# The causal mask of the first query tile: from a matmul on TensorE to a fused add-and-maximum on VectorE

## The edit

The mask matmul (identity times the table) is issued for tile 1 alone. For tile 0, the single reduction of a 128x512 unit becomes two instructions, one a head, of 128x256 each: scores plus table, written back into the bank, with the row maximum accumulated on the way.

```diff
+LOWEST = -3.0e38
@@ scores
-                    nc.tensor.matmul(to[:, k * n:(k + 1) * n], qs[0:96, PER_KV * g + j, tile * P:(tile + 1) * P], ks[0:96, g, 0:n],
-                                     start=True, stop=True, skip_group_check=True)
-                    last = nc.tensor.matmul(to[:, (k + 1) * n - 2 * P:(k + 1) * n], ident, causal_q, start=False, stop=True, skip_group_check=True)
+                    last = nc.tensor.matmul(to[:, k * n:(k + 1) * n], qs[0:96, PER_KV * g + j, tile * P:(tile + 1) * P], ks[0:96, g, 0:n],
+                                            start=True, stop=True, skip_group_check=True)
+                    if tile:
+                        last = nc.tensor.matmul(to[:, (k + 1) * n - 2 * P:(k + 1) * n], ident, causal_q, start=False, stop=True, skip_group_check=True)
                 last.then_inc(s_done, 1)
@@ reduce
                 if tile == 0:
-                    nc.vector.tensor_reduce(row_max[:, heads[0]:heads[-1] + 1], source[:, :].rearrange("p (h k) -> p h k", h=2),
-                                            AX.X, ALU.max).then_inc(s_read, 1)
+                    for k, j in enumerate(heads):
+                        part = source[:, k * 2 * P:(k + 1) * 2 * P]
+                        last = nc.vector.tensor_tensor_reduce(part, part, causal_q, 1.0, LOWEST,
+                                                              ALU.add, ALU.max, row_max[:, j:j + 1])
+                    last.then_inc(s_read, 1)
```

## The program it belongs to

```python
scores = jnp.einsum('bhqd,bhkd->bhqk', q, k) / math.sqrt(HEAD_DIM)
causal = k_pos <= q_pos
masked = jnp.where(causal[None, None], scores, NEG)
chunk_max = padded.reshape(b, N_HEADS, s, n_chunks, CHUNK).max(axis=-1)
_, topk_idx = jax.lax.top_k(chunk_max, k_top)
...
final = jnp.where(allowed, scores, NEG)
attn = jax.nn.softmax(final, axis=-1)
out = jnp.einsum('bhqk,bhkd->bhqd', attn, v)
```

## The kernel as it stood

| | before |
|---|---|
| median of 3 runs | 324.84 us (323.48 to 327.11) |
| span of the profiled execution, slowest core (core 3) | 326.0 us |
| its own mean granted TensorE clock | 0.974 |
| cores of the profiled execution, spans | 315.1 to 326.0 us |
| PE busy | 297.7 us, 91% |
| DVE busy | 253.6 us, 78% |
| ACT busy | 227.0 us, 70% |
| POOL busy | 157.5 us, 48% |

### One profiled run, no edit

How to read it: one execution, slowest core, us unless ns; L and a number is a source line. 1 busy time by engine, 2 the same in 40 slices (tenths; PEclk the granted TensorE clock), 3 DMA queues, 4 the chain that set the end, 5 groups by cost and what they waited for, 6 DMA issues and landing times.

```text
span 326.0 us, 7202 instructions; the slowest of 8 cores (315.1 to 326.0 us)
## 1 busy us (share of the span) xinstructions
PE 297.7 (91%) x2739; PEld 228.7 (70%) x2739; DVE 253.6 (78%) x533; ACT 227.0 (70%) x505; POOL 157.5 (48%) x164
## 2 busy tenths in 40 slices
PE   6789979989989989998999989998999979999990
PEld 2335857857766655445978878887888858888880
DVE  1769986588999869767777877888688848888885
ACT  3747353356589965316798979997789848888892
POOL 4012740363566738018319575657484644556313
PEclk9799989999999999999999999999999979999996
DMA  6999655025737657899999999999999999300003
GB/s 173 311 323 294 177 127 116 19 58 172 233 108 190 73 144 121 146 175 199 197 193 164 208 183 179 214 174 186 182 200 196 178 206 218 114 0 0 3 2 129
DMA packets 18642, 51.20 MB, mean 157 GB/s; under 512 B 2264, under 2 KB 9336, under 8 KB 16760
## 3 DMA queue, kind: packets, MB, share of 16 engines
q0 software_dynamic: 2016, 22.02, 39.5%
q1 hardware_dynamic: 16160, 27.41, 30.3%
q10 hardware_dynamic: 432, 1.31, 1.3%
HBM read 69.98 MB, written 2.78 MB: 223 GB/s over the span
## 4 chain that ended last, share of the span: by engine, by line
DMA 51%; PE 31%; SPq 5%; POOL 5%; DVE 3%; issue 2%; ACT 1%; POOLq 0%; DVEq 0%; ACTq 0%
DMA x_space<-w 25%; PE bank L1258 12%; DMA w_in<-z_rows 11%; PE bank L1273 8%; PE bank L973 5%; DMA w_in<-woT 4%; DMA slot_space<-w_second 3%; DMA q_stack<-q_turned 2%; DMA k_turned<-rope_stage 2%; DMA q_turned<-rope_stage 2%; DMA sz_gu<-slot_space 2%; PE bank L1056 2%; SPq L537 1%; PE bank L1103 1%; POOL x_space L673 1%
## 5 line engine op out<-in xcount | busy, mean ns | idle before, releaser
L1545 DVE TENSOR_TENSOR bank<-bank,scales_in_sbuf 128x512 f32<-128x512 f32 x173 | 120.1, 698 | 32.6 <-PE bank L1258 26.3
L934 ACT ACTIVATE bank<-bank,scales_in_sbuf 128x256 f32<-128x256 f32 x318 | 129.2, 444 | 22.9 <-PE bank L1258 10.1
L1258 PE MATMUL bank<-q_stack,w_space 128*128 128x256 f16 x384 | 54.6, 276 | 1.2 <-DMA w_space<-w 1.1
L973 PE MATMUL bank<-x_space,w_space 128*128 128x256 f16 (+1 forms) x240 | 38.5, 301 | 5.1 <-DVE w_space L1326 4.5
L1258 PEld LDWEIGHTS bank<-q_stack,w_space 128*128 128x128 f16 x384 | 37.5, 99 | 6.8 <-issue 1.3
L768 POOL CAST rope_stage<-k_stack 128x256 f16<-128x256 f32 x28 | 11.1, 395 | 61.8 <-PE bank L1273 46.1
L1258 PE MATMUL bank<-q_stack,x_space 128*128 128x256 f16 x256 | 37.1, 275 | 2.9 <-DMA x_space<-w 2.9
L880 ACT ACTIVATE x_space<-bank 128x512 f32<-128x512 f32 (+2 forms) x48 | 24.7, 526 | 20.1 <-PE bank L1087 10.9
L973 PEld LDWEIGHTS bank<-x_space,w_space 128*128 128x128 f16 x240 | 22.5, 99 | 19.9 <-DVE x_space L1332 6.1
L1258 PEld LDWEIGHTS bank<-q_stack,x_space 128*128 128x128 f16 x256 | 24.9, 98 | 6.7 <-issue 3.4
L673 POOL TENSOR_TENSOR w_space<-w_space,w_in 128x1024 f16<-128x1024 f16 x12 | 25.4, 2117 | 1.0 <-DMA w_in<-z_rows 1.0
(11 more groups left out here) (139 smaller groups left out, 554.9 us busy)
## 6 DMA issues: line engine op xcount, KB each, us to landing
w_space<-w POOLq DMA_DIRECT2D x6, 1536.0 KB, 34.7
w_in<-z_rows SPq DMA_DIRECT2D x14, 512.0 KB, 35.6
x_space<-w POOLq DMA_DIRECT2D x4, 1536.0 KB, 50.9
w_in<-woT SPq DMA_DIRECT2D x8, 512.0 KB, 6.6
slot_space<-w POOLq DMA_DIRECT2D x2, 1536.0 KB, 24.9
turn_space<-w POOLq DMA_DIRECT2D x2, 1536.0 KB, 30.6
w_in<-w_late SPq DMA_DIRECT2D x8, 320.0 KB, 8.8
x_space<-xT SPq DMA_DIRECT2D x8, 256.0 KB, 7.4
```

The costliest lines, as they stand in the source:

```text
L934: last = nc.scalar.activation(part, part, ACT.Copy, scale=by[:, half:half + 1])
L973: return nc.tensor.matmul(out, lhs(a, kt), rhs(c, kt), start=(begins and kt == 0 and n == 0), stop=(kt == KT - 1 and n == len(PARTS) - 1), ...
L1258: last = nc.tensor.matmul(halves[chain(i)][:, half, :], weights(i)[:, half * HID + g * P:half * HID + (g + 1) * P], x1s[a][:, g, :], start ...
L1545: nc.vector.tensor_tensor(halves[b], halves[b], over_tokens(by), ALU.mult).then_inc(dve_took, 1)
```

## Timing with the edit

The edit saved 1.2% of the run time.

Timed against each other in 20 runs each, the changed kernel took 322.35 us and the kernel before 326.52 us (medians); the ratio is 0.9878, with a 95% interval of 0.9853 to 0.9902, so 1.2% faster. Timed again on another chip, the ratio was 0.9966 (0.9933 to 0.9999). Without the slow executions (one die longer at a lower clock, or over 1.5% above the fastest), the changed kernel's median was 321.3 us in both timings, and that of the kernel before 326.1 us in the first and 322.9 in the second. So the two sizes differ by the kernel before.

The account below looks back on a forecast made before the run. The prediction took attention to be bound by TensorE and VectorE, both nearly full, with the chain mostly through TensorE. Savings and additions nearly cancel: 324.84 less about 0.3 us gives 324.5 us, range 321.8 to 328.2 us.

Parts of the forecast that it names:

- likeliest case: Whole kernel: time within 1% of the kernel before, chance 0.72.
- faster by over 1%: Whole kernel: the outcome given chance 0.10, against 0.18 for slower by over 1%.
- TensorE and VectorE hand work to each other: Attention, 31 to 116 us: both engines nearly full, handing over once a group of heads, about every 9.4 us.
- the matmuls stand on TensorE's path: First tile's mask matmuls, just ahead of the bias turn: removing four saves 0.44 us a group, 3.5 us in sum.
- VectorE carries 0.1 to 0.4 us more a group: Attention: four 256-column instructions, 1.4 to 1.7 us, replace two reductions, 1.3 us; 1 to 3 us over 8 groups.
- the two nearly cancel: Attention: 0.44 us saved against 0.1 to 0.4 us added a group, at most 1 us won or lost by its end.
- the full DMA queues hide part of the shift: Behind attention, from 125 us on: queues full with weights hide part of a shift of at most 1 us.

## Looking back

### Why the prediction was right in its range, and wrong in its likeliest case

The main cause of the gain is TensorE's dropped mask matmuls. With them dropped alone the kernel took 0.9941 (0.9905 to 0.9976) of the time before and attention's group steps were 2.56 us shorter; with the fused VectorE instructions alone it took 0.9981 (0.9944 to 1.0018) and the steps were 0.84 us longer; with both, the change, they were 1.37 us shorter. (A group step is the time from one of the eight head groups to the next; their sum is taken on cores with an unlowered clock.)

The forecast was 324.5 us within 321.8 to 328.2, almost no change, with faster by over 1% at 0.10. The measured 322.35 us lies in the range, and that is in part luck: the forecast was built on 324.84 us, the median of three runs of the kernel before, which took 326.52 us over 20. Against its base the range is 0.991 to 1.010, and the measured ratio of 0.9878 lies outside, on the side that was given 0.10; the ratio of the repeated timing, 0.9966, lies inside. Point by point:

- That TensorE and VectorE hand work to each other and that the matmuls stand on TensorE's path was right, for a part of attention: the step from group 1 to group 2 (of 0 to 7) shrank from 14.45 to 14.01 us, the 0.44 us of four matmuls.
- That VectorE carries 0.1 to 0.4 us more a group was right: 1.50 us for the four fused passes (each the add and the running maximum over 256 columns) against 1.19 for the two reductions that they replace. The price was read from a 256-column product of bank and table, 0.42 us long with the next 0.35 us behind; the pass took 0.46 with 0.38.
- The step that failed is that the two nearly cancel, "leaving at most 1 us won by the end of attention". It set a saving against a cost as though both acted in every group. They act in different ones. The saving acts in the three steps from group 1 to group 4, the cost mostly in two later ones, 4 to 5, where VectorE had no idle time, and 6 to 7; 1.37 us remain.
- Under it lies a term that was left out. In the step from group 2 to 3, TensorE waited for the queries of group 3, on their way through DRAM and back (1.35 us on one core); the matmuls gone, the step shrank from 10.50 to 9.07 us, 1.0 us more than the matmuls' own time. The wait was in the trace of before, 0.1 to 2.1 us on its eight cores, and no term of the sum. Why the way back is shorter without the matmuls was not isolated.
- A second term left out works the other way. The added 0.31 us put one small bias instruction behind a GpSimd instruction instead of ahead of it: 2.15 us instead of 0.35. Right behind the bias VectorE had 0.82 us of idle time, more than the passes' 0.31; with the held bias the step 6 to 7 grew by 0.60 us instead. In the step 5 to 6 the same collision was there before the change, and hid the passes' 0.31 us.
- That the full DMA queues hide part of the shift was wrong. The feed-forward part did not become longer: 158.3 to 157.8 us and 156.8 to 156.0, mean of the cores in two pairs of traces, with waits for weights shorter by 0.7 and 0.5 us. The first weights were asked for 2.1 and 2.5 us earlier, so the stream moved with attention instead of standing still.

What stays open is the size. The traces account for 1.3 to 1.6 us at the end of the feed-forward part, mean of the cores, and for 2.8 us on the slowest core, in single executions. The first timing says about 4 us, the repeated one, on another chip, about 1. The changed kernel's own time was the same in both timings (321.3 us), the kernel before's was not (326.1 and 322.9 us); why is not known. With one GpSimd instruction of 1.9 us ahead of the weight loads the kernel took 0.9959 (0.9921 to 0.9998), but the loads went out at the same time as in the change (mean 115.9 us against 117.5 and 116.0), so this tells nothing of the stream. With three, the loads went out 6.0 us later and the kernel took 1.017 (1.0089 to 1.0252), but the added work also slowed VectorE, and TensorE's clock fell to 1.2 GHz for some us on every core. How much of the slowest core's gain comes from the earlier weights is not shown.

### What to carry to other kernels

Where two engines lead in turns, do not net a saving on one against a cost on the other: mark, stage by stage, which one leads, and count each only there. If an added instruction is to delay another, read from the trace that it did. Before pricing removed instructions by their own length, look for a wait for a round trip right behind them; moving its start may remove it whole. A small VectorE instruction with two SBUF inputs that runs just ahead of a long GpSimd one is a cliff: here 0.3 us of work ahead of it cost 1.8 us in its length. Where it already runs behind, more work ahead of it was free.

### What the runs showed of the hardware

- A fused add-and-maximum over 128x256 from a bank, written back, took 0.46 us and 0.38 us from start to start; reading its maximum is an instruction of 0.14 us that ran beside the next pass.
- The bias instruction of VectorE, both inputs in SBUF, takes 0.28 us alone. When it began while GpSimd ran a 128x1024 instruction (104 records), it took 1.16 to 2.17 us and ended 0.15 us behind GpSimd's, whenever it had begun. The fused passes, which read a bank and one SBUF table, kept to 0.42 to 0.48 us beside GpSimd.
- The same change gave 0.9878 (0.9853 to 0.9902) and 0.9966 (0.9933 to 0.9999) in two timings on different chips; for a gain this small, one timing on one chip did not give the size.
